# Attention: one VectorE maximum over a pair of score tiles in place of one for each tile

## The chip, the core and the metric

The kernel runs on one core of one Trainium2 chip. The metric is the device time of one execution in microseconds. The times given are of runs without the profiler; the rows come from one profiled execution. Engines are TensorE (PE, its weight loads PEld), VectorE (DVE), ScalarE (ACT), GpSimd (POOL) and SyncE (SP, which starts most DMAs).

## The reference

Three layers in a row, each with a residual: half a mixture-of-experts FFN, attention, half the same FFN again. Input x is 16 batches of 512 tokens of 128 features. The change touches the attention alone:

```python
q = split_heads(lin(x, Wq, bq))          # 16 heads of 8
k = split_heads(lin(x, Wk, bk))
v = split_heads(lin(x, Wv, bv))
rel = rel_emb[r[None, :] - r[:, None] + (MAX_LEN - 1)]
qk = jnp.einsum('bhld,bhrd->bhlr', q, k) / np.sqrt(HEAD_DIM)
qk = qk + jnp.einsum('bhld,lrd->bhlr', q, rel)
att = jax.nn.softmax(qk, axis=-1)
out = jnp.einsum('bhlr,bhrd->bhld', att, v)
out = lin(out.transpose(0, 2, 1, 3).reshape(B, L, D_MODEL), Wo, bo)
```

## The kernel before

`build` emits `ffn`, `attention`, `ffn`; each has one instruction stream for each engine, ordered by semaphores. In the attention a score tile is 128 rows (16 heads by 8 query rows) by 512 keys, one PSUM bank in float32. There are 1024 of them, numbered n: 64 for each of the 16 batches. Two tiles, 2U and 2U+1, make pair U. Three pairs of banks (`psS`, `NPAIR` = 3, `BANKS` = 6) rotate. Sixteen tiles make a group G; a group's softmax output is multiplied with the values together.

What each engine does, in its order:

- **GpSimd** spreads the queries into block form for each pair, once for the keys and once for the relative positions (L1312, L1314), four pairs ahead at most. Once a group it computes the reciprocals of the row sums (L1291) and spreads them (L1293), and multiplies a finished output (L1301).
- **TensorE** runs, at step n, `keys_part(n + 2)` and `rel_part(n)`, each in two halves of 64 rows, interleaved so that the four quadrants of the array work at once. A float32 matmul is two instructions in the profile, so a step is two rounds of four. `keys_part(n)` first writes the bank of tile n; it waits for the exponential of tile n - 6 (semaphore `s_p`, L1364), which frees the bank, and for GpSimd (`s_ex`). `rel_part(n)` adds the relative term and signals `s_sc`. After steps 5, 9, 13 and 17 counted from a group's start (`VAT`) it runs a quarter of the values matmuls of the group before (L1339), the last quarter with L1346, which sums the reciprocals.
- **VectorE** takes, pair after pair, the negated row maximum of each tile of pair U (L1461, into `neg_max`, signal `s_mx`), and then transposes the probabilities of pair U - 1 in one operation over both tiles (L1454, signal `s_tr`), for which it waits until both exponentials are done.
- **ScalarE** takes the exponential of each tile with that maximum as bias and sums the rows (L1487, two instructions in the profile: ACTIVATE and ACTIVATION_READ_ACCUMULATOR; signal `s_p`). At the third tile of a group it copies a finished values block out of PSUM (L1473). Behind each of the first four exponentials of a batch it copies a quarter of the batch's values into `values_diag` (L1500).

The only lines of TensorE that matter to the order are:

```python
                if h == 0:
                    ...
                    wait(pe, (s_p, n - BANKS + 1))
```

Of the kernel before, what the change touches and what calls it, by code (L numbers as in the profile page):

```python
# [14 lines left out]
AX = mybir.AxisListType.X  # L15
# [33 lines left out]
NPAIR = 3  # L49
BANKS = 2 * NPAIR  # L50
# [20 lines left out]
def wait(eng, *pairs):  # L71

    pairs = [(s, v) for s, v in pairs if not (isinstance(v, int) and v <= 0)]
    for _, v in pairs:
        if not isinstance(v, int):
            eng.compute_val(v)  # L76
    for s, v in pairs:
        eng.wait_ge(s, v)  # L78
# [1144 lines left out]
def attention(K):  # L1223

    nc, T, sb, ps, rec, otd = (K[k] for k in ("nc", "T", "sb", "ps", "rec", "otd"))

    with ExitStack() as c:
# [7 lines left out]
        nmx = [sb(c, f"neg_max{s}", [P, 2]) for s in range(NPAIR)]  # L1235
# [9 lines left out]
        psS = [ps(c, f"ps_scores{s}", [P, 2, L]) for s in range(NPAIR)]  # L1245
# [12 lines left out]
        @block.sync  # L1258
        def _(sp):
            def load(b):  # L1260
                q = b % RING
                load_batch(sp, K, b, (KT[q], QA[q], QB[q], VT[q]), s_in[q], range(2 * A8 + 5))

            for b in range(1, RING):
                load(b)
            for b in range(1, B + 1):
                q = (b - 1) % RING
                sp.wait_ge(s_o, b * NG)
                sp.dma_start(otd[b - 1], OT[q][:].rearrange("p a t -> p (a t)")).then_inc(s_ot, 16)
                sp.wait_ge(s_ot, 16 * b)  # L1270
                if b == B - 4:
                    for k in range(4):
                        sp.dma_start(K["Os"][k][:], otd[k]).then_inc(K["s_os"][k], 16)
                if b + 2 < B:
                    sp.wait_ge(s_sc, b * NQ)
                    sp.wait_ge(s_ex, b * NQ)
                    sp.wait_ge(s_we, 4 * b)
                    load(b + 2)
# [167 lines left out]
        @block.vector  # L1446
        def _(dve):
            def transpose(U):

                G, pair = U // (GT // 2), U % (GT // 2)  # L1450
                dve.wait_ge(s_p, 2 * U + 2)
                if pair == 0:
                    wait(dve, (s_pv, G - 1))
                nc.vector.transpose(PT[G % 2][:, :, 2 * pair:2 * pair + 2, :, :].rearrange("p r i h a -> p r (i h a)"),  # L1454
                                    Pr[U % NPAIR][:].rearrange("p i (r x) -> p r i x", x=32)).then_inc(s_tr, 1)

            for U in range(B * NQ // 2):
                for n in (2 * U, 2 * U + 1):
                    dve.wait_ge(s_sc, n + 1)
                    wait(dve, (s_p, n + 1 - BANKS))  # L1460
                    nc.vector.reduce_max(nmx[U % NPAIR][:, n % 2:n % 2 + 1], psS[U % NPAIR][:, n % 2, :], AX, negate=True  # L1461
                                         ).then_inc(s_mx, 1)
                if U >= 1:
                    transpose(U - 1)
            transpose(B * NQ // 2 - 1)
            head(dve)

        @block.scalar
        def _(act):
            def spread_out(G):  # L1470
                wait(act, (s_o, G))
                act.wait_ge(s_pv, G + 1)
                nc.scalar.activation(ri[:], psV[G % 2][:], ACT.Copy).then_inc(s_ri, 1)  # L1473

            for w in W:
                for hh in range(4):
                    nc.scalar.activation(w[:, hh, :, :, :].rearrange("p r k d -> p (r k) d"),
                                         zero[:, 0:HD].unsqueeze(1).broadcast_to([P, KEYS32 * 4, HD]), ACT.Copy).then_inc(s_wz, 1)
            for n in range(B * NQ):
                b, U, G, tt = n // NQ, n // 2, n // GT, n % GT  # L1480
                s = U % NPAIR
                act.wait_ge(s_mx, n + 1)
                if n % 2 == 0:
                    wait(act, (s_tr, U + 1 - NPAIR))
                if tt == 0:
                    wait(act, (s_rr, G - 1))
                nc.scalar.activation(Pr[s][:, n % 2, :], psS[s][:, n % 2, :], ACT.Exp, bias=nmx[s][:, n % 2:n % 2 + 1],  # L1487
                                     accum_out=rs[:, G % 2, tt:tt + 1]).then_inc(s_p, 1)
                if tt == 2 * NORM - 2 and G >= 2:
                    spread_out(G - 2)  # L1490
                k = n % NQ
                if 0 <= k < 4:

                    q = b % RING
                    act.wait_ge(s_wz, 8)
                    wait(act, (s_pv, (b - 1) * NG))
                    act.wait_ge(s_in[q], NIN * (b // RING + 1))
                    p = slice(32 * k, 32 * k + 32)
                    src = VT[q][p, :].rearrange("p (r hh d) -> p hh r d", hh=4, d=HD)
                    nc.scalar.activation(W[b % 2][p, :, :, k, :], src, ACT.Copy).then_inc(s_we, 1)  # L1500
            spread_out(B * NG - 2)
            spread_out(B * NG - 1)
# [49 lines left out]
```

## Time and profile before

| | |
|---|---|
| time without the profiler | 2148.76 us, median of 3 (2144.2 to 2152.46) |
| profiled execution | span 2432.0 us; the profile gives no other time for it |
| busy | PE 85%, DVE 77%, ACT 54%, POOL 51% |
| attention | first reduction 632.9 us, last 1826.0 us after the start of the span |
| mean granted TensorE clock | 0.930 over the span |

The profiled execution is longer than one without the profiler. Its stages, their order and the distances between instructions are what it is read for.

### The profile page before, as it was taken

Reading aid. Unit: us, or ns where it says so; the run is one execution under the profiler, and the core shown is the slowest. Engines: PE = TensorE matmul, PEld = TensorE weight load, DVE = VectorE, ACT = ScalarE, POOL = GpSimd, SP = SyncE. Lnnn points to the kernel's source line nnn. Section 1 sums busy time; section 2 is a strip of 40 time slices with the busy share of each in tenths; the row PEclk is TensorE's granted clock in tenths of the full one; section 3 lists DMA queues with packets and bytes.
Section 4 is the critical chain, followed back from the end, with each engine's and each line's share of the span. In section 5 each row is a group of like instructions: output and inputs, shape, how many; then the busy total and the mean of one; then the engine's idle time right before and its main releaser. Section 6 shows DMA issues by size and latency. Waiting matters only on the chain. (4 is left out here: it accounts for less than half of the span.)

```text
span 2432.0 us, 64005 instructions
## 1 busy us (share of the span) xinstructions
PE 2069.3 (85%) x22860; PEld 1252.4 (51%) x22861; DVE 1884.1 (77%) x4073; ACT 1303.7 (54%) x3174; POOL 1246.9 (51%) x1841
## 2 busy tenths in 40 slices
PE   7555988877899999999999999999996544788891
PEld 4334988863344444444444444444444333788890
DVE  6444655657799999999999999999995443655566
ACT  4332444538666666666666666666663322444450
POOL 3655444443455655565555555655553556444441
PEclk8667999989999999999999999999997767899996
DMA  4223242228501112011110021210003231222217
GB/s 151 68 64 91 91 140 61 61 81 245 141 2 37 37 37 35 8 33 37 37 37 23 16 37 37 54 31 7 7 7 133 78 96 48 70 63 62 61 51 216
DMA packets 168318, 157.30 MB, mean 65 GB/s; under 512 B 52370, under 2 KB 140562, under 8 KB 167506
## 3 DMA queue, kind: packets, MB, share of 16 engines
q1 hardware_dynamic: 148896, 117.75, 18.3%
q0 software_dynamic: 17280, 35.56, 4.3%
q8 instruction: 158, 2.59, 0.4%
q14 instruction: 110, 0.90, 0.1%
q10 hardware_dynamic: 1874, 0.51, 0.1%
HBM read 90.96 MB, written 66.75 MB: 65 GB/s over the span
## 5 line engine op out<-in xcount | busy, mean ns | idle before, releaser
L1379 PE MATMUL ps_scores<-c_relw,stat_rel 64*64 64x512 f32 x4096 | 937.3, 596 | 0.0
L1487 ACT ACTIVATE probs<-ps_scores,neg_max 128x512 f32<-128x512 f32 x1024 | 694.9, 683 | 397.0 <-DVE neg_max L1461 395.8
L1461 DVE TENSOR_REDUCE neg_max<-ps_scores 128x1 f32<-128x512 f32 x1024 | 644.7, 662 | 8.5 <-PE ps_scores L1379 7.5
L1454 DVE STREAM_TRANSPOSE probs_T<-probs 128x1024 f32<-128x1024 f32 x512 | 626.6, 1224 | 0.1
L1367 PE MATMUL ps_scores<-keys,stat_keys 64*64 64x512 f32 x2560 | 588.1, 595 | 0.5 <-ACT probs L1487 0.5
L1379 PEld LDWEIGHTS ps_scores<-c_relw,stat_rel 64*64 64x64 f32 x4096 | 278.5, 132 | 277.9 <-issue 208.6
L1367 PE MATMUL ps_scores<-c_batch,stat_keys 64*64 64x512 f32 x1536 | 352.6, 595 | 4.6 <-POOL stat_rel L1314 2.6
L1339 PEld LDWEIGHTS ps_values<-probs_T,values_diag 128*32 128x32 f32 x8192 | 208.2, 109 | 204.9 <-issue 203.7
L1312 POOL TENSOR_TENSOR stat_keys<-queries_by_head,c_mask 128x128 f32<-128x128 f32 x320 | 151.8, 474 | 312.9 <-PE ps_scores L1379 312.9
L1339 PE MATMUL ps_values<-probs_T,values_diag 128*32 128x128 f32 x8192 | 276.1, 276 | 0.8 <-DVE probs_T L1454 0.8
L1367 PEld LDWEIGHTS ps_scores<-keys,stat_keys 64*64 64x64 f32 x2560 | 171.5, 132 | 122.7 <-issue 112.6
L1487 ACT ACTIVATION_READ_ACCUMULATOR probs<-ps_scores,neg_max 128x1 f32 x1024 | 201.1, 196 | 0.0
L1291 POOL TENSOR_TENSOR row_recip<-row_sum,minus_one 128x16 f32<-128x16 f32 x64 | 185.8, 2903 | 6.7 <-ACT probs L1487 6.7
L1312 POOL TENSOR_TENSOR stat_keys<-c_batch,c_mask 128x128 f32<-128x128 f32 x192 | 91.2, 475 | 186.6 <-PE ps_scores L1379 186.5
L402 POOL DMA_INDIRECT dispatched<-f2d_n,f2d_idx x128 | 122.8, 960 | 119.0 <-DVE f2d_idx L558 82.1
L402 POOL DMA_INDIRECT dispatched<-f1d_n,f1d_idx x128 | 124.7, 974 | 103.4 <-DVE f1d_idx L558 66.7
L408 POOL DMA_INDIRECT expert_out<-f1d_n,f1x_to x94 | 92.1, 980 | 105.2 <-issue 105.2
L1367 PEld LDWEIGHTS ps_scores<-c_batch,stat_keys 64*64 64x64 f32 x1536 | 103.2, 132 | 81.6 <-issue 73.1
L408 POOL DMA_INDIRECT expert_out<-f2d_n,f2x_to x94 | 92.6, 986 | 101.7 <-issue 101.7
L1016 PE MATMUL f1d_bank<-f_Wd,f1d_act 128*128 x852 | 112.2, 282 | 35.7 <-DVE f1d_n L666 20.0
L1314 POOL TENSOR_TENSOR stat_rel<-queries_by_row,c_mask 128x128 f32<-128x128 f32 x320 | 137.6, 430 | 0.0
L674 DVE TENSOR_TENSOR f1d_act<-f1d_bank,f1d_act 128x512 f32<-128x512 f32 x71 | 48.7, 686 | 114.6 <-ACT f1d_act L872 100.1
(305 smaller groups left out, 3894.2 us busy)
## 6 DMA issues: line engine op xcount, KB each, us to landing
c_batch<-dispatched SPq DMA_DIRECT2D x142, 129.0 KB
qkv_record<-f1c_rec SPq DMA_DIRECT2D x16, 768.0 KB, 3.9
c_Os<-expert_out SPq DMA_DIRECT2D x32, 256.0 KB, 4.2
c_batch<-qkv_record SPq DMA_DIRECT2D x24, 256.0 KB
keys<-qkv_record SPq DMA_DIRECT2D x20, 256.0 KB
f1c_Y<-expert_out SPq DMA_DIRECT2D x16, 256.0 KB, 4.2
attn_out_T<-attn_out SPq DMA_DIRECT2D x16, 256.0 KB, 2.0
c_Os<-attn_out_T SPq DMA_DIRECT2D x16, 256.0 KB
```

The costliest lines, as they stand in the source:

```text
L402: pool.indirect_dma_start(xd, bass.IndirectOffsetOnAxis(idx[:, k, t:t + 1], 0), n0[k][s % NR][:, j, :], None).then_inc(s_sc[s % 4], 16)
L408: pool.indirect_dma_start(yd, bass.IndirectOffsetOnAxis(to[y][:, g:g + 1], 0), Ys[y][:, g, :], None).then_inc(s_st[q], 16)
L1016: m = nc.tensor.matmul(xY[:, g, :], xh[q][:, k, g * P:(g + 1) * P], w, start=k == 0 and g == 0, stop=k == FC - 1 and g == NS - 1, skip_gro ...
L1291: nc.gpsimd.tensor_tensor(rr[:, G % 2, :], rs[:, G % 2, :], minus[:], ALU.pow).then_inc(s_rr, 1)
L1312: nc.gpsimd.tensor_tensor(SK[u % NS][:], qk, mk, ALU.mult).then_inc(s_ex, 1)
L1314: nc.gpsimd.tensor_tensor(SR[u % NS][:], qr, mr, ALU.mult).then_inc(s_ex, 1)
L1339: nc.tensor.matmul(psV[G % 2][32 * hh:32 * hh + 32, 0, :, :].rearrange("p t a -> p (t a)"), w[:, hh, r, :, :].rearrange("p k d -> p (k d)" ...
L1367: m = nc.tensor.matmul(out, SK[n // 2 % NS][p, h, :, :].rearrange("p h a -> p (h a)"), KT[q][p, h, :], start=True, stop=False)
L1379: m = nc.tensor.matmul(out, SR[n // 2 % NS][p, h, :, :].rearrange("p h a -> p (h a)"), R[p, w0:w0 + L], start=False, stop=True)
L1454: nc.vector.transpose(PT[G % 2][:, :, 2 * pair:2 * pair + 2, :, :].rearrange("p r i h a -> p r (i h a)"), Pr[U % NPAIR][:].rearrange("p i ...
L1461: nc.vector.reduce_max(nmx[U % NPAIR][:, n % 2:n % 2 + 1], psS[U % NPAIR][:, n % 2, :], AX, negate=True).then_inc(s_mx, 1)
L1487: nc.scalar.activation(Pr[s][:, n % 2, :], psS[s][:, n % 2, :], ACT.Exp, bias=nmx[s][:, n % 2:n % 2 + 1], accum_out=rs[:, G % 2, tt:tt + 1 ...
```

## The change

The two reductions of a pair, each over 512 columns, become one instruction over both tiles, with two results for each row. It waits for the scores of both tiles (`s_sc` at 2U + 2) and for the exponential that last read the second result's place, and signals `s_mx` once. ScalarE waits, for either tile of pair U, for U + 1 signals. The elements reduced are the same.

```diff
             for U in range(B * NQ // 2):
-                for n in (2 * U, 2 * U + 1):
-                    dve.wait_ge(s_sc, n + 1)
-                    wait(dve, (s_p, n + 1 - BANKS))
-                    nc.vector.reduce_max(nmx[U % NPAIR][:, n % 2:n % 2 + 1], psS[U % NPAIR][:, n % 2, :], AX, negate=True
-                                         ).then_inc(s_mx, 1)
+                dve.wait_ge(s_sc, 2 * U + 2)
+                wait(dve, (s_p, 2 * U + 2 - BANKS))
+                nc.vector.reduce_max(nmx[U % NPAIR][:], psS[U % NPAIR][:], AX, negate=True).then_inc(s_mx, 1)
                 if U >= 1:
                     transpose(U - 1)
...
             for n in range(B * NQ):
                 b, U, G, tt = n // NQ, n // 2, n // GT, n % GT
                 s = U % NPAIR
-                act.wait_ge(s_mx, n + 1)
+                act.wait_ge(s_mx, U + 1)
```

## Rows read from the trace of the kernel before

**Rows 1.** Window: its us, busy PE, PEld, DVE, ACT, POOL; clock; DMA share, GB/s.

```profile
1000.00:1100.00 100.00, 100.00 (x1429) 43.07 (x1425) 99.95 (x130) 67.94 (x186) 56.78 (x104) 1.00 0.11 23
```

**Rows 2.** Groups by line: count, busy us, mean ns, idle before.

```profile
L1461 DVE TENSOR_REDUCE neg_max<-ps_scores 128x1 f32<-128x512 f32 x1024 | 644.7, 662 | 8.5 <-PE ps_scores L1379 7.5
L1454 DVE STREAM_TRANSPOSE probs_T<-probs 128x1024 f32<-128x1024 f32 x512 | 626.6, 1224 | 0.1
```

**Rows 3.** Timeline of VectorE: start us, duration us, what; two stretches.

```profile
1080.59 1.25 DVE L1461 TENSOR_REDUCE neg_max<-ps_scores 128x1 f32<-128x512 f32 x2
...
1400.48 1.39 DVE L1461 TENSOR_REDUCE neg_max<-ps_scores 128x1 f32<-128x512 f32 x2
1401.80 1.23 DVE L1454 STREAM_TRANSPOSE probs_T<-probs 128x1024 f32<-128x1024 f32 x1
1402.95 1.25 DVE L1461 TENSOR_REDUCE neg_max<-ps_scores 128x1 f32<-128x512 f32 x2
...
1405.28 1.25 DVE L1461 TENSOR_REDUCE neg_max<-ps_scores 128x1 f32<-128x512 f32 x2
```

**Rows 4.** Timeline of TensorE, same stretch.

```profile
1397.96 1.08 PE L1339 MATMUL ps_values<-probs_T,values_diag 128*32 128x128 f32 x32
...
1400.54 0.59 PE L1379 MATMUL ps_scores<-c_relw,stat_rel 64*64 64x512 f32 x1
...
1402.78 1.08 PE L1339 MATMUL ps_values<-probs_T,values_diag 128*32 128x128 f32 x32
...
1405.14 0.59 PE L1379 MATMUL ps_scores<-c_relw,stat_rel 64*64 64x512 f32 x1
...
1406.86 0.59 PE L1379 MATMUL ps_scores<-c_relw,stat_rel 64*64 64x512 f32 x1
...
1407.39 1.08 PE L1339 MATMUL ps_values<-probs_T,values_diag 128*32 128x128 f32 x32
1408.40 0.64 PE L1367 MATMUL ps_scores<-keys,stat_keys 64*64 64x512 f32 x1
...
1408.88 0.59 PE L1367 MATMUL ps_scores<-keys,stat_keys 64*64 64x512 f32 x1
...
1409.75 0.59 PE L1379 MATMUL ps_scores<-c_relw,stat_rel 64*64 64x512 f32 x1
...
1410.17 0.59 PE L1379 MATMUL ps_scores<-c_relw,stat_rel 64*64 64x512 f32 x1
```

**Rows 5.** Source view of L1461: duration ns min/median/max, first and last start, its waits.

```profile
L1461 DVE TENSOR_REDUCE neg_max<-ps_scores x1024: 641/664/693, 632.9 to 1826.0; 128x1 f32<-128x512 f32 x171
...
  PE ps_scores L1379: 7.5, 2
```

**Rows 6.** Source view of L1367: one of its waits, us and times.

```profile
  ACT probs L1487: 2.8, 7
```

**Rows 7.** Timeline of ScalarE, steady stretch, with the idle time before.

```profile
1403.64 0.69 ACT L1487 ACTIVATE probs<-ps_scores,neg_max 128x512 f32<-128x512 f32 x1 [0.75 <-DVE neg_max L1461]
```

**Rows 8.** Timeline of ScalarE at the start of a batch.

```profile
1081.27 0.69 ACT L1487 ACTIVATE probs<-ps_scores,neg_max 128x512 f32<-128x512 f32 x1 [0.88 <-DVE neg_max L1461]
...
1081.95 0.61 ACT L1500 ACTIVATE values_diag<-c_batch 32x512 f32<-32x512 f32 x1
...
1087.08 0.69 ACT L1487 ACTIVATE probs<-ps_scores,neg_max 128x512 f32<-128x512 f32 x1
```

**Rows 9.** Timeline of TensorE at the start of the same batch.

```profile
1080.31 1.08 PE L1339 MATMUL ps_values<-probs_T,values_diag 128*32 128x128 f32 x32
...
1085.13 1.08 PE L1339 MATMUL ps_values<-probs_T,values_diag 128*32 128x128 f32 x32
...
1087.06 0.59 PE L1367 MATMUL ps_scores<-c_batch,stat_keys 64*64 64x512 f32 x1
...
1088.01 0.64 PE L1379 MATMUL ps_scores<-c_relw,stat_rel 64*64 64x512 f32 x1
...
1089.88 1.08 PE L1339 MATMUL ps_values<-probs_T,values_diag 128*32 128x128 f32 x32
```

## The prediction

> **What bounds the kernel now.** I read five views, in this order. The windows come first: the attention lies between about 630 and 1830 us of the span, TensorE and VectorE are both busy for all of a stretch there, and the granted clock is 1.00, the 2.4 GHz level [rows 1]. The change touches nothing outside. Busy shares do not say which of two full engines leads, since matmuls are pipelined, so I went by pitches, the distance between starts. The groups give the VectorE work of one pair of tiles: two TENSOR_REDUCE and one STREAM_TRANSPOSE [rows 2]. In the timeline of VectorE a pair repeats after 2.32 us (1402.95 to 1405.28), of which the transpose holds the engine for 1.15 (1401.80 to 1402.95) and the two reductions for the other 1.17 [rows 3]. Eight pairs, a group of 16 tiles, would be 18.56 us.
>
> In the timeline of TensorE, a block of values matmuls (L1339) comes after every second pair of score tiles. Its starts lie 4.61 us apart (1402.78 to 1407.39), and 4.82 us apart where the block ends with L1346 (1397.96 to 1402.78) [rows 4]. A group of 16 tiles has three of the first kind and one of the second: 3 x 4.61 + 4.82 = 18.65 us. The source view measures the result: the 1024 reductions start from 632.9 to 1826.0, 1193.1 us or 18.64 per group [rows 5]. So TensorE sets the pace, by a hair: VectorE alone would need 18.56. Two details agree. VectorE's recorded idle is 7.5 us in two waits [rows 5], but once per group a pair of reductions lasts 1.39 instead of 1.25, and starts its second reduction at 1400.48 + 1.39 - 0.66 = 1401.21, which is 0.08 after the matmul from 1400.54 ended (1401.13) [rows 3, 4]. VectorE waited for a score tile. TensorE, by the source view of L1367, waited for ScalarE 2.8 us in all, 7 times [rows 6]. The chain of waits that ended last covers the end of the second FFN alone and says nothing here.
>
> **The change, part by part.** Removed: 512 of 1024 reductions. Two of 128x512 hold VectorE for 1.17 us, 0.585 each; at one element per cycle of a transpose (1.15 for 1024, of which a part is fixed) the 512 elements cost about 0.535, so the fixed part of a reduction is some 0.05. A merged reduction should then hold VectorE for 1.17 - 0.05 = 1.12 us, and show a duration of 0.664 + 0.535 = 1.20 [rows 3, 5]. The trace has no reduction over two tiles. Bounds: no saving at all, 1.17 and 1.25; or a saving of all that a duration has over its elements, 0.664 - 0.535 = 0.13, so 1.04 and 1.12. I take the middle because the pitches measure it. The gain on VectorE is 512 x 0.05 = 26 us, and I book it as zero: VectorE already keeps ahead of TensorE, which covers the saving; without that cover it would be worth up to 26 us.
>
> The Trainium skill, page Perfetto Trace Analysis, section Optimizing Scalar/DVE Operations, gives the fixed overhead of a VectorE access to PSUM as about 125 ns. The trace does not agree: pitches leave about 0.05 us per reduction. By the page's figure the 512 saved overheads would be an estimated 64 us, by the rows 26. The same section says that grouping helps a saturated engine, and that breaking up instructions helps where VectorE causes bubbles on others. The first would favour the change, the second speaks against it; the sums here go by the rows.
>
> Added: two waits in effect. The merged reduction cannot start until the second tile of its pair is scored, and the exponential of the first tile cannot start until both maxima are there. What is queued behind: on VectorE the transpose of the previous pair; on ScalarE both exponentials; and TensorE's matmul into the score bank six tiles on (L1364 waits for the exponential that frees the bank). So I followed three pairs in the rows.
>
> Steady state. Tile 7's scores end at 1405.14 + 0.59 = 1405.73 [rows 4]. Before, the first reduction of tiles 6 and 7 started at 1405.28 [rows 3]; now it waits until 1405.73 + 0.08 = 1405.81. The pair is then 1.12 + 1.15 = 2.27, so that of tiles 8 and 9 starts at 1408.08, where before it was 1405.28 + 2.32 = 1407.60. Its result takes 1.20 and 0.03 to release ScalarE (1402.95 to 1403.64 was 0.69 for a duration of 0.66 [rows 3, 7]): the exponential of tile 8 starts at 1409.31. From the start of an exponential to the matmul that it releases I take 0.93, measured where TensorE did wait: 1087.08 to 1088.01 [rows 8, 9]. So the matmul of tile 14 can start at 1410.24, and TensorE wants it at 1410.17 [rows 4]. It is late by 0.07. As a loop over four pairs: 2.27 + 1.23 + 0.93 + 4.77 (matmul start 1405.57, one pitch of 0.43 after the one at 1405.14, to the end of tile 11's at 1409.75 + 0.59 = 1410.34) + 0.08 = 9.28, against 2 x 4.61 = 9.22. The loop that also holds the block with L1346 takes 2 x 9.28 + 0.21 = 18.77 per group, 0.12 more than TensorE's 18.65. In the first of the four groups of a batch the next term covers it, so 48 groups x 0.12 = **5.8 us**.
>
> Batch starts. At the first four tiles of a batch ScalarE copies a quarter of values_diag behind each exponential (0.61 us for the first), and once the copy L1473. It runs without a gap from the exponential of tile 0 (1081.27) to that of tile 4 (1087.08), 5.81 us [rows 8]. The latter already holds TensorE up: the matmul starts at 1088.01, not at 1087.06 + 2 x 0.43 = 1087.91, and the two blocks around it lie 4.75 apart instead of 4.61 [rows 9]. There is no slack left, and whatever delays tile 0's exponential goes through in full. Now: the odd pair before (tiles -2 and -1) was scored at about 1078.66 (1.71, one pair's four pitches, before tile 1's 1080.37; tile 1's last round starts some 0.53 before the block at 1080.31, as in [rows 4], and ends after 0.59). Its reduction starts at 1078.74, that of tiles 0 and 1 at 1081.01 instead of 1080.59 [rows 3], and tile 0's exponential at 1081.01 + 1.23 = 1082.24 instead of 1081.27 [rows 8]: 0.97 later. Tiles 3 and 4 follow by the same 0.97, the matmul moves from 1088.01 to 1088.98. TensorE loses 0.97 at each of 16 batch starts: **15.5 us**. VectorE's transpose of tiles 2 and 3 also waits for the later exponential of tile 3, but by the same reckoning it ends at 1088.6, as the next pair is scored, and costs nothing more. At the end of the attention the last exponential is half a reduction later: **0.5 us**. The copies, the POOL work and every DMA keep their order and their count.
>
> Sum: 5.8 + 15.5 + 0.5 = 21.8 us slower, on a profiled span of 2432.0 us: 2453.8. The timed median is 2148.8, 283 us less than that span; the profile gives no other time of that execution. The attention runs at the full matmul rate in the profile, so I place that difference in the FFN stages and add the sum unscaled: **2170.6 us**, 1.0% more. With the bounds of the merged reduction: at 1.17 and 1.25 the loop is 9.38, a group 18.97, so 48 x 0.32 = 15.4, and batch starts 16 x 1.07 = 17.1, together with the end 33, or 2182. At 1.04 and 1.12 the loop is 9.12, below TensorE's pace, batch starts are 16 x 0.81 = 13.0, together 13.5, or 2162.
>
> **The rivals.** A: the forecast above, 2162 to 2182.
>
> B: faster. VectorE is what paces the attention. The point that decides: around each block of values TensorE's pitch is longer than 0.43 (0.53 before it, 1406.86 to 1407.39, and 0.48 after it, 1408.40 to 1408.88 [rows 4]). If these 0.15 us per block, 0.60 in the four of a group, were waiting for VectorE and not the change of shape in the array, TensorE could go at 18.05 per group, and VectorE's new 18.16 would set the time. All of the 26 us would come out: 2123. For it: VectorE has hardly any recorded idle, and the page's first rule above is this case. Against it: these gaps have the same size where VectorE is ahead of TensorE and where it lags, no release by VectorE or ScalarE stands beside them, and the late second reduction.
>
> C: no change. The reuse of a bank has more room than I think, because 0.93 holds only for an engine that had stopped, or because ScalarE's queue catches up; only the start and end cost, 1 to 6 us: 2149 to 2155. For it: the steady loop is over by 0.06 alone. Against it: the batch start is at zero slack in the trace.
>
> D: much slower. The reduction over two banks costs more than two single ones, say another 0.1 us per pair: VectorE then needs 8 x 2.42 = 19.36 per group, above TensorE, and 64 x 0.71 = 45 plus the batch starts is some 60: 2210. Nothing in the rows shows it; nothing excludes it.
>
> **How the numbers follow.** A 0.60, B 0.12, C 0.17, D 0.11. The range leaves out B and most of D: 2147 to 2190; A's own is 2162 to 2182. A measurement of this kernel tells about 0.5%, or 10.7 us, from no change. Faster is B, 0.12. Same is C and a little of A's low end, 0.21. Slower is the rest, 0.67.
>
> **What would show it.** In the profile after: 512 reductions of 128x2 from 128x1024 with a duration of 1.20, and 1.12 from start to the transpose; VectorE with idle that TensorE ends, some 0.3 us a pair; ScalarE waiting for it up to 1.4 a pair instead of 0.88 [rows 8]; waits of L1367 for ScalarE, about 1 us at each batch start and below 0.1 elsewhere; blocks of L1339 still 4.61 apart in most places and some 5.7 at batch starts; the attention some 1215 us. Wrong would be: the blocks closer than 4.61 (then B), no waits of L1367 (C), or a duration above 1.25 (D).

## The result and the profile after

The changed kernel takes 2177.39 us (median of 4, 2175.91 to 2177.7) against 2149.24 us (median of 4, 2144.2 to 2152.46): ratio 1.0133, interval 1.012 to 1.0146. It is slower by some 28 us, where 21.8 were forecast.

The groups by line of the changed kernel (count, busy us, mean ns, idle before) and the source views of its reduction (L1460) and of L1367:

```profile
L1485 ACT ACTIVATE probs<-ps_scores,neg_max 128x512 f32<-128x512 f32 x1024 | 695.4, 683 | 423.3 <-DVE neg_max L1460 421.3
L1454 DVE STREAM_TRANSPOSE probs_T<-probs 128x1024 f32<-128x1024 f32 x512 | 629.8, 1230 | 5.9 <-ACT probs L1485 5.9
L1460 DVE TENSOR_REDUCE neg_max<-ps_scores 128x2 f32<-128x1024 f32 x512 | 616.8, 1205 | 40.7 <-PE ps_scores L1379 35.7
```

```profile
L1460 DVE TENSOR_REDUCE neg_max<-ps_scores x512: 1183/1200/1226, 499.1 to 1718.4; 128x2 f32<-128x1024 f32 x171
...
  PE ps_scores L1379: 35.7, 80
```

```profile
  ACT probs L1485: 16.6, 54
```

The change does what it says: 512 reductions, 1.20 us each as forecast. VectorE is less busy, and now waits for scores 80 times (35.7 us) where it waited twice for 7.5 us [rows 5]. TensorE waits for ScalarE 54 times, 16.6 us, where it was 7 times and 2.8 us [rows 6]. Of the 54, 45 lie at the starts of batches 1 to 15 (0.25, 0.17 and 0.46 us at each) and 9 at the start of the attention; none lies in the steady stretch, where the holes are too short to be listed as waits. They show only in the distances between matmuls, below. From the first to the last reduction the attention takes 1718.4 - 499.1 = 1219.3 us. Before it was 1193.1 to the second reduction of the last pair, so some 1192.5 to the first: 26.8 us more. That is nearly all of the 28 us.

The span of the profiled execution before was 2432.0, that of the one after is 2175.4. Windows of the two traces, before the attention, in it, and after it (columns as in [rows 1]), first of the kernel before, then of the changed one:

```profile
0.00:630.00 630.00, 474.56 (x3048) 384.10 (x3049) 357.00 (x1343) 288.05 (x571) 293.14 (x340) 0.88 0.36 109
632.90:1826.00 1193.10, 1190.61 (x16713) 510.32 (x16705) 1191.82 (x1533) 795.03 (x2172) 683.64 (x1221) 1.00 0.14 29
1827.00:2432.00 605.00, 400.85 (x3076) 355.81 (x3073) 334.27 (x1196) 216.85 (x425) 267.18 (x274) 0.84 0.29 88
```

```profile
0.00:496.00 496.00, 434.41 (x3048) 362.88 (x3050) 358.32 (x1343) 291.29 (x572) 297.12 (x342) 0.96 0.46 139
499.10:1719.50 1220.40, 1210.34 (x16716) 522.33 (x16709) 1182.27 (x1022) 796.05 (x2171) 684.67 (x1220) 1.00 0.13 28
1719.50:2175.40 455.90, 372.38 (x3077) 342.96 (x3076) 336.00 (x1197) 220.60 (x427) 270.95 (x274) 0.92 0.39 117
```

The FFN stages of the profiled execution before were longer by 630 - 496 = 134 and 605 - 456 = 149 us, together the 283 by which it exceeds the timed runs; VectorE did the same work in them; the granted clock was 0.88 and 0.84 there, where the second trace has 0.96 and 0.92. What made that execution longer is not shown. The attention was not touched by it: its clock is 1.00, and outside the batch starts its blocks lie the same distances apart as those of e7 below, whose span is 2143.5. So the sum could be added unscaled, as the prediction did.

Now the steady stretch of the changed kernel. The timelines of TensorE, VectorE and ScalarE:

```profile
1018.20 1.08 PE L1339 MATMUL ps_values<-probs_T,values_diag 128*32 128x128 f32 x32
...
1020.56 0.59 PE L1379 MATMUL ps_scores<-c_relw,stat_rel 64*64 64x512 f32 x1
...
1021.05 0.64 PE L1379 MATMUL ps_scores<-c_relw,stat_rel 64*64 64x512 f32 x1
...
1021.53 0.59 PE L1379 MATMUL ps_scores<-c_relw,stat_rel 64*64 64x512 f32 x1
...
1022.92 1.08 PE L1339 MATMUL ps_values<-probs_T,values_diag 128*32 128x128 f32 x32
...
1025.28 0.59 PE L1379 MATMUL ps_scores<-c_relw,stat_rel 64*64 64x512 f32 x1
...
1027.53 1.08 PE L1339 MATMUL ps_values<-probs_T,values_diag 128*32 128x128 f32 x32
```

```profile
1016.60 1.22 DVE L1460 TENSOR_REDUCE neg_max<-ps_scores 128x2 f32<-128x1024 f32 x1 [0.31 <-PE ps_scores L1379]
1017.74 1.23 DVE L1454 STREAM_TRANSPOSE probs_T<-probs 128x1024 f32<-128x1024 f32 x1
1018.90 1.18 DVE L1460 TENSOR_REDUCE neg_max<-ps_scores 128x2 f32<-128x1024 f32 x1
1020.01 1.22 DVE L1454 STREAM_TRANSPOSE probs_T<-probs 128x1024 f32<-128x1024 f32 x1
...
1025.93 1.22 DVE L1460 TENSOR_REDUCE neg_max<-ps_scores 128x2 f32<-128x1024 f32 x1
```

```profile
1020.12 0.69 ACT L1485 ACTIVATE probs<-ps_scores,neg_max 128x512 f32<-128x512 f32 x1 [0.54 <-DVE neg_max L1460]
```

Blocks of values now start 1022.92 - 1018.20 = 4.72 apart and then 4.61. In the longer one there is a hole between two rounds of score matmuls: 1020.56 to 1021.05, 0.49, where [rows 4] has 0.43. The loop can be walked in these rows. The reduction at 1016.60 waited for scores; the next pair's starts 2.30 later (1018.90); its exponential 1.22 after that (1020.12); TensorE goes on 0.93 after that (1021.05); the scores of the odd pair end at 1025.28 + 0.59 = 1025.87, and its reduction starts at 1025.93. That is 9.33 us for four pairs.

The start of a batch, TensorE first, then VectorE, then ScalarE:

```profile
1032.25 1.08 PE L1339 MATMUL ps_values<-probs_T,values_diag 128*32 128x128 f32 x32
...
1037.07 1.08 PE L1339 MATMUL ps_values<-probs_T,values_diag 128*32 128x128 f32 x32
...
1040.84 0.61 PE L1367 MATMUL ps_scores<-keys,stat_keys 64*64 64x512 f32 x1 [0.46 <-ACT probs L1485]
...
1042.72 1.08 PE L1339 MATMUL ps_values<-probs_T,values_diag 128*32 128x128 f32 x32
```

```profile
1032.84 1.19 DVE L1460 TENSOR_REDUCE neg_max<-ps_scores 128x2 f32<-128x1024 f32 x1
```

```profile
1034.06 0.69 ACT L1485 ACTIVATE probs<-ps_scores,neg_max 128x512 f32<-128x512 f32 x1 [0.81 <-DVE neg_max L1460]
...
1039.92 0.69 ACT L1485 ACTIVATE probs<-ps_scores,neg_max 128x512 f32<-128x512 f32 x1
```

ScalarE again runs from tile 0 (1034.06) to tile 4 (1039.92) without a listed wait, in 5.86 us where it was 5.81, and TensorE starts 0.92 after the latter. The exponential of tile 0 starts 1.81 after the block before it (1034.06 - 1032.25), where it was 0.96 (1081.27 - 1080.31 [rows 8, 9]): 0.85 later, and with the 5.86 it is 0.90 at tile 4. The next block (1037.07 to 1042.72) is 5.65 long, where it was 4.75 in [rows 9].

The distances between block starts over the whole attention, read off the timeline of TensorE, repeat from the second batch on to 0.02 us. One batch is 16 blocks:

| kernel | distances in a batch | sum |
|---|---|---|
| before | 4.75, then 4.61 and every fourth 4.82 | 74.72 |
| after | 5.64, then 4.61, 4.72, 4.82, 4.72 in turn | 76.44 |

The difference is 1.72 us per batch: 0.89 at the batch start and 7 x 0.12 in the seven longer blocks. Over the whole attention it adds up as follows. At 14 of the 15 batch starts that have blocks on both sides the long distance grows by 0.89, 12.5 us; at the first of them it grows by only 0.16, since the kernel before already had 5.48 there. The longer blocks, 109 of them, are 13.0 us. From the first reduction to the first block it is 22.80 where it was 21.88, 0.92 more, and the last two blocks lie 2.95 apart where they lay 2.13, 0.82 more. From the first reduction to the last block the attention takes 1223.3 us where it took 1196.1, 27.2 more.

### The profile page after: what moved, and what is told of

Same layout as the page of the kernel before. It is cut to its first block and busy times, and to the rows that moved or that the text cites. A ratio compares the mean times of both kernels' runs of the same rounds, so it can differ in the third digit from the quotient of the medians.

```text
span 2175.4 us, 62984 instructions
## 1 busy us (share of the span) xinstructions
PE 2020.2 (93%) x22860; PEld 1229.9 (57%) x22861; DVE 1876.6 (86%) x3561; ACT 1311.0 (60%) x3174; POOL 1255.1 (58%) x1841
## 3 DMA queue, kind: packets, MB, share of 16 engines
q1 hardware_dynamic: 148896, 117.75, 20.4%
## 5 line engine op out<-in xcount | busy, mean ns | idle before, releaser
L1379 PE MATMUL ps_scores<-c_relw,stat_rel 64*64 64x512 f32 x4096 | 956.7, 599 | 0.0
L1460 DVE TENSOR_REDUCE neg_max<-ps_scores 128x2 f32<-128x1024 f32 x512 | 616.8, 1205 | 40.7 <-PE ps_scores L1379 35.7
L1367 PE MATMUL ps_scores<-keys,stat_keys 64*64 64x512 f32 x2560 | 599.1, 597 | 4.6 <-ACT probs L1485 4.6
L1379 PEld LDWEIGHTS ps_scores<-c_relw,stat_rel 64*64 64x64 f32 x4096 | 285.5, 132 | 255.4 <-issue 193.3
L1367 PE MATMUL ps_scores<-c_batch,stat_keys 64*64 64x512 f32 x1536 | 359.3, 597 | 8.0 <-ACT probs L1485 5.5
L1367 PEld LDWEIGHTS ps_scores<-keys,stat_keys 64*64 64x64 f32 x2560 | 164.2, 131 | 145.9 <-issue 126.9
L1367 PEld LDWEIGHTS ps_scores<-c_batch,stat_keys 64*64 64x64 f32 x1536 | 98.7, 131 | 96.4 <-issue 85.2
L1003 PE MATMUL f1d_bank<-f1x_Xh,f1x_Th 128*128 128x256 f32 x426 | 126.2, 296 | 0.0
L1003 PE MATMUL f2d_bank<-f2x_Xh,f2x_Th 128*128 128x256 f32 x426 | 126.2, 296 | 0.0
L1004 PE MATMUL f1d_bank<-f1x_Xl,f1x_Th 128*128 128x256 f32 x426 | 120.3, 282 | 0.0
```

Source lines behind the costliest of these rows:

```text
L1003: nc.tensor.matmul(dst, wh, Xh[q][:], start=True, stop=False)
L1004: nc.tensor.matmul(dst, wh, Xl[q][:], start=False, stop=False)
L1367: m = nc.tensor.matmul(out, SK[n // 2 % NS][p, h, :, :].rearrange("p h a -> p (h a)"), KT[q][p, h, :], start=True, stop=False)
L1379: m = nc.tensor.matmul(out, SR[n // 2 % NS][p, h, :, :].rearrange("p h a -> p (h a)"), R[p, w0:w0 + L], start=False, stop=True)
L1460: nc.vector.reduce_max(nmx[U % NPAIR][:], psS[U % NPAIR][:], AX, negate=True).then_inc(s_mx, 1)
```

## The experiments

The theory is that TensorE paces the attention, and that the change costs because exponentials come late, which frees score banks late. The rivals are that the merged instruction or a wait on two tiles costs by itself, or that VectorE paces. All ratios are to the kernel before. Between kernels whose blocks lie the same distances apart (e7, e8 and e13 below) the ratios still range from 0.998 to 1.001, so differences under 0.3% are read from the block distances and not from the times. In the traces of the experiments the span outside the attention (less the stretch from the first to the last reduction) ranges from 951 to 958.5 us, though no edit touches it; differences of a few us that the blocks do not have are of that size.

**e1: VectorE waits for the pair, two reductions.**

```diff
-                    dve.wait_ge(s_sc, n + 1)
+                    dve.wait_ge(s_sc, 2 * U + 2)
```

> Two reductions as before, but both wait for the scores of both tiles; ScalarE waits tile by tile as before. Theory (TensorE paces; what costs is an exponential that comes late and so frees a score bank late): in the steady stretch the first exponential of an even pair releases TensorE at 0.68 + 0.69 + 0.93 = 2.30 us after its scores, TensorE needs it at 2.72, so blocks of values matmuls stay 4.61 apart. Only the batch starts are later, by VectorE's 0.3 to 0.45 us each: 5 to 7 us in 16 batches, ratio 1.002 to 1.0035. Rival 1 (the single instruction over two tiles is what costs): no change, 1.000. Rival 2 (any wait for the second tile costs all of the loss): 1.012.

Measured: 2158.92 us, ratio 1.0064 (1.0051 to 1.0078). All blocks are 4.61 and 4.82 but the one at a batch start, 5.35. So there is no steady loss, as expected; the batch start loses 0.60, more than the 0.3 to 0.45 expected. The exponential of tile 0 starts 1.56 after the block's start (1026.04 after 1024.48), in the kernel before 0.96 (1006.55 after 1005.59). VectorE gains only 18.65 - 18.56 = 0.09 us on TensorE in a group, so once it is late it hardly catches up. 16 x 0.60 = 9.6 us; the attention in the trace is 9.0 longer, and the remaining 4 us of the 13 were not located.

**e2: ScalarE waits for the pair, two reductions.**

```diff
-                act.wait_ge(s_mx, n + 1)
+                act.wait_ge(s_mx, 2 * U + 2)
```

> Two reductions as before, started tile by tile; ScalarE waits for both maxima before the first exponential of a pair. Theory: the exponential starts 0.59 later, 0.22 + 1.28 + 0.93 = 2.43 us after the scores against 2.72, so the steady stretch holds 4.61; at each batch start the exponential of tile 0 is 0.59 later and all of it goes to TensorE: 16 x 0.55 = 9 us, ratio 1.004. Rival 1 (the instruction itself): 1.000. Rival 2 (ScalarE's wait alone is the whole loss): 1.012.

Measured: 2157.96 us, ratio 1.0058 (1.0044 to 1.0071). The same picture: 4.61 and 4.82, and 5.35 at the batch start, 0.60 more, against 0.55 expected.

**e3: both waits, two reductions.** Both edits above.

> Both waits of the change, with two reductions of 128x512 in place of one of 128x1024. Theory: the loop over four pairs is 2.35 + 1.28 + 0.93 + 4.82 + 0.06 = 9.44 us against 9.22 for TensorE, so about every other block is 4.83 instead of 4.61, and batch starts lose 1.0: per batch 7 x 0.22 + 1.0 = 2.5, in all 40 us, ratio 1.019, worse than the changed kernel since the merged instruction's saving is missing. Rival 1 (the merged instruction is what costs): near 1.000. Rival 2 (the two waits only add, with no loop): 1.006 to 1.008, the sum of the two runs with one wait each.

Measured: 2191.33 us, ratio 1.0213 (1.0199 to 1.0227), 45 us where 40 were expected. The two waits alone cost 13 and 12 us; together 45. Three blocks of the steady stretch:

```profile
1002.37 1.08 PE L1339 MATMUL ps_values<-probs_T,values_diag 128*32 128x128 f32 x32
...
1007.22 1.08 PE L1339 MATMUL ps_values<-probs_T,values_diag 128*32 128x128 f32 x32
...
1011.86 1.08 PE L1339 MATMUL ps_values<-probs_T,values_diag 128*32 128x128 f32 x32
```

They lie 4.85 and 4.64 apart. A batch is 5.67, then 4.61, 4.85, 4.82, 4.85, 4.64, 4.82, 4.82 and so on, sum 77.40, 2.68 more than before. The loop shows only when both waits are there. The kernel has no merged instruction and is slower than the changed one, so the instruction is not what costs; it wins back 77.40 - 76.44 = 0.96 us per batch.

**e4: less VectorE work, the waits of before.** The maximum is taken over the first 256 of 512 keys.

```diff
-psS[U % NPAIR][:, n % 2, :], AX, negate=True
+psS[U % NPAIR][:, n % 2, 0:L // 2], AX, negate=True
```

> The kernel before with the maximum taken over the first 256 keys of each tile only (the other 256 are left out of the maximum; all else is computed). VectorE works 512 x 2 x 0.27 = 273 us less in the attention. Theory (TensorE paces at 18.65 us per group): blocks stay 4.61 and 4.82 apart, only the 0.14 us at each batch start can vanish, so 0 to 3 us less, ratio 0.9985 to 1.000. Rival (VectorE paces the attention, and gaps around the blocks are waits for it): TensorE goes to 18.05 per group, 64 x 0.6 = 38 us less, ratio 0.982.

Measured: 2140.97 us, ratio 0.9978 (0.9969 to 0.9987), 5 us. The group of its reductions, and a window:

```profile
L1461 DVE TENSOR_REDUCE neg_max<-ps_scores 128x1 f32<-128x256 f32 x1024 | 400.4, 410 | 224.1 <-PE ps_scores L1379 224.1
```

```profile
1000.00:1100.00 100.00, 100.00 (x1432) 42.90 (x1427) 81.94 (x130) 70.34 (x187) 58.05 (x104) 1.00 0.12 23
```

VectorE is now idle 18% of the window and waits 224 us for scores. TensorE's blocks are still 4.61 and 4.82 (18.64 per group); only the 4.75 at batch starts is gone, so a batch is 74.57. In the blocks the work taken from VectorE is worth nothing beyond that: TensorE paces, and the longer rounds around a block are its own.

**e5: the merged reduction over half the keys.** The changed kernel with `psS[U % NPAIR][:, :, 0:L // 2]`.

> The changed kernel, with the maximum over the first 256 keys of each tile only (the other 256 are left out of the maximum): one instruction over both tiles and both of its waits stay, but the exponentials start some 0.6 us earlier. Theory (lateness against TensorE's need is the whole cost): the loop is 9.33 - 0.53 for the reduction itself - 0.4 because VectorE no longer lags, below 9.22, so all blocks are 4.61 and 4.82 and the time is that of the two half-maximum reductions, ratio 0.997 to 1.000. Rival (a wait or an instruction over two tiles costs by itself, whatever its length): 1.010 or more.

Measured: 2153.46 us, ratio 1.0027 (1.0016 to 1.0038). The expectation of 1.000 or less was missed. The steady part of it held: all blocks are 4.61 and 4.82 with both waits in place and an instruction over both tiles. The batch start is 5.12, 0.51 above the 4.61 expected. Timeline of ScalarE there (tiles 0, 2 and 4), and TensorE's wait:

```profile
1023.73 0.69 ACT L1485 ACTIVATE probs<-ps_scores,neg_max 128x512 f32<-128x512 f32 x1 [0.28 <-DVE neg_max L1460]
...
1026.83 0.69 ACT L1485 ACTIVATE probs<-ps_scores,neg_max 128x512 f32<-128x512 f32 x1 [0.49 <-DVE neg_max L1460]
...
1030.01 0.69 ACT L1485 ACTIVATE probs<-ps_scores,neg_max 128x512 f32<-128x512 f32 x1
```

```profile
1030.94 0.61 PE L1367 MATMUL ps_scores<-keys,stat_keys 64*64 64x512 f32 x1 [0.28 <-ACT probs L1485]
```

Tile 0 is early enough, but tile 2 has to wait 0.49 until tile 3 is scored too. ScalarE, whose chain from tile 0 to 4 had no gap in [rows 8], now has one in the middle, and all of it reaches tile 4. It is the same cost (a late exponential where nothing is to spare) by another way than I had put it.

**e6 and e7: the copies spread out**, in the changed kernel and in the one before. The four copies into `values_diag` go behind tiles 1, 5, 9 and 13 of a batch, where ScalarE idles.

```diff
-                k = n % NQ
-                if 0 <= k < 4:
+                k = (n % NQ - 1) // 4
+                if n % 4 == 1 and k < 4:
```

> The changed kernel with the four copies into values_diag behind tiles 1, 5, 9 and 13 of a batch in place of tiles 0 to 3, each behind the second exponential of a pair, where ScalarE idles. Theory (two separate costs, batch starts and the steady loop): the long block at a batch start (5.64) falls to 4.72, the steady pattern stays 4.72, 4.61, 4.72, 4.82; a batch is 74.57 + 8 x 0.11 = 75.5 us against 74.72 before, 16 x 0.75 = 12 us slower than before, ratio 1.005 to 1.006. Rival (one cost that shows itself only where the copies are): ratio 0.998.

> The kernel before with the same spread copies. Theory: the 0.14 us at each batch start and the 0.9 of the first go, every batch is 74.57 us, 3 us less, ratio 0.9985, and the time is that of the half-maximum kernel, since in both TensorE has nothing to wait for. Rival (VectorE paces the attention): no change, 1.000, and above the half-maximum kernel.

Measured: e6 2163.27 us, ratio 1.0071 (1.0056 to 1.0086); e7 2143.87 us, ratio 0.9983 (0.9973 to 0.9994). In e6 the long block is gone; blocks of 4.72 alternate with 4.61 and 4.82, sum 75.51. In e7 a batch is 74.57. So the two terms are separate: e6 keeps the steady one, (75.51 - 74.57) x 16 = 15 us over e7, and 19 us were measured; 5 of the 19 lie outside the attention in the two traces (958.5 against 953.5).

**e8 and e13: merged only in every second pair**, spread copies in both. e8 merges pairs of even number, e13 of odd number; the others keep the two reductions of before.

```diff
+                if U % 2 == 0:          # e13: U % 2 == 1
+                    dve.wait_ge(s_sc, 2 * U + 2)
+                    wait(dve, (s_p, 2 * U + 2 - BANKS))
+                    nc.vector.reduce_max(nmx[U % NPAIR][:], psS[U % NPAIR][:], AX, negate=True).then_inc(s_mx, 1)
+                else:
...
-                act.wait_ge(s_mx, n + 1)
+                act.wait_ge(s_mx, 3 * (n // 4) + (1, 1, 2, 3)[n % 4])   # e13: (1, 2, 3, 3)
```

> Spread copies, and one reduction over both tiles for pairs of even number only; pairs of odd number keep two reductions that start tile by tile. Theory (the loop needs both: VectorE starting the odd pair late, and the exponential of the even pair starting after both maxima): the even pair's exponential comes 0.12 + 1.23 + 0.93 = 2.3 us after its scores against 2.72, no wait, all blocks 4.61 and 4.82, ratio 0.998, although half of the merged reductions are in. Rival (each merged reduction costs its share): half of the loss of the changed kernel with spread copies, 1.003.

> Four blocks per group as before, spread copies, one reduction for pairs of odd number only. Theory (the loop needs the odd pair's late start together with the even pair's late exponential): the even pair starts 0.6 us after its scores and its first exponential releases TensorE at 0.65 + 0.69 + 0.93 = 2.27 against 2.72, so blocks stay 4.61 and 4.82, ratio 0.998, as with even pairs merged. Rival (each merged reduction costs its share): 1.003.

Measured: e8 2146.12 us, ratio 0.9995 (0.9984 to 1.0006); e13 2149.05 us, ratio 1.0006 (0.9997 to 1.0014). In both, every batch is 74.57 with blocks of 4.61 and 4.82, as in e7. Half of the merged reductions cost the attention nothing in either place: the loop needs the odd pair's late start and the even pair's late exponential. The times lie 2 and 5 us above e7 with equal blocks. In the traces first to last reduction is 1190.0, 1190.1 and 1190.0 (e8, e13, e7) and the rest of the span 954.7, 957.1 and 953.5, so that difference is outside the attention; its cause is not known.

**e9, e10 and e12: the values in two blocks of twice the length per group** (`VAT = (9, 17)`), spread copies in all. TensorE changes its array shape half as often. e9 has two reductions, e10 the merged one everywhere, e12 the merged one for U mod 4 = 0 and 3 only.

> Two reductions, spread copies, and the values matmuls in two blocks per group (after steps 9 and 17) in place of four, so that TensorE changes its array shape half as often. Theory: TensorE needs 18.65 - 2 x 0.15 = 18.35 us per group, now less than VectorE's 18.56, so VectorE paces: 64 x 0.09 = 5 us less than with spread copies alone, ratio to the kernel before 0.996; the starts of eight matmuls pairs lie 9.28 apart. Rival (a block twice as long starves VectorE, three pairs of banks do not cover it): slower than spread copies alone, 1.000 or more.

> The changed kernel (all pairs in one reduction) with spread copies and two blocks of values per group. Theory (an exponential that comes late holds TensorE): the loop over four pairs that holds a long block is 2.30 + 1.22 + 0.93 + 3.6 + 2.0 + 0.06 = 10.1 us against TensorE's 9.07, some 20.4 per group, so 64 x 1.6 = 100 us slower than the kernel before, ratio near 1.045. Rival (with TensorE relieved VectorE paces, and the merged reduction saves what it promised): VectorE at 18.2 per group, ratio 0.985.

> Two blocks of values per group, spread copies, and one reduction over both tiles only for the pairs U with U mod 4 = 0 or 3, whose exponentials release no score bank that TensorE wants behind a long block; the others keep two reductions. Theory: no loop holds TensorE, VectorE needs 18.36 per group and TensorE 18.35, so 64 x 0.28 = 18 us less than the kernel before, ratio 0.992: a version better than both kernels. Rival (merged reductions cost wherever they are): above the version with two blocks and no merging. Third: VectorE still waits at the long blocks: between 0.992 and 0.998.

Measured: e9 2146.03 us, ratio 0.9992 (0.9983 to 1.0); e10 2271.68 us, ratio 1.0581 (1.0568 to 1.0595); e12 2141.59 us, ratio 0.9971 (0.996 to 0.9982).

e10 sets the two views furthest apart: either VectorE paces once TensorE is relieved, or TensorE is held by exponentials more than ever. It was 123 us slower, where the theory had 100. Its blocks are 10.20 and 10.42 apart, 20.62 per group; the loop was put at 10.1, and the group at 20.4. Timelines of VectorE and of TensorE, the matmuls that waited:

```profile
1006.24 1.23 DVE L1460 TENSOR_REDUCE neg_max<-ps_scores 128x2 f32<-128x1024 f32 x1 [1.05 <-PE ps_scores L1379]
```

```profile
1008.42 0.61 PE L1367 MATMUL ps_scores<-c_batch,stat_keys 64*64 64x512 f32 x1 [0.52 <-ACT probs L1485]
1010.68 0.61 PE L1367 MATMUL ps_scores<-c_batch,stat_keys 64*64 64x512 f32 x1 [0.31 <-ACT probs L1485]
1012.56 1.95 PE L1339 MATMUL ps_values<-probs_T,values_diag 128*32 128x128 f32 x64
```

VectorE and TensorE wait for each other in turn. In e9 the blocks are 9.29 and 9.35 apart, 18.64 per group as before and not the 18.56 expected, and the ratio is 0.9992 and not 0.996. VectorE, then ScalarE, then TensorE, in its trace:

```profile
1002.42 1.32 DVE L1461 TENSOR_REDUCE neg_max<-ps_scores 128x1 f32<-128x512 f32 x2
...
1004.81 1.25 DVE L1461 TENSOR_REDUCE neg_max<-ps_scores 128x1 f32<-128x512 f32 x2
...
1021.06 1.32 DVE L1461 TENSOR_REDUCE neg_max<-ps_scores 128x1 f32<-128x512 f32 x2
```

```profile
1005.50 0.69 ACT L1487 ACTIVATE probs<-ps_scores,neg_max 128x512 f32<-128x512 f32 x1 [0.67 <-DVE neg_max L1461]
```

```profile
1006.43 0.64 PE L1379 MATMUL ps_scores<-c_relw,stat_rel 64*64 64x512 f32 x1
```

VectorE hardly stops here: seven pairs of a group take 2.32 each (1004.81 to 1021.06 is 16.25), and the one with a pair of reductions of 1.32 takes 2.39. TensorE now waits, and goes on 0.93 after the exponential (1005.50 to 1006.43). So in e9 it is VectorE that paces, as expected; what it loses to 18.56 is the 0.07 in one pair of a group, whose cause was not followed. e12 has 9.16 and 9.35, 18.51 against 18.36 expected, and a ratio of 0.9971 against 0.992. So merging half of the pairs wins 0.13 per group here. e12 is 0.3% faster than the kernel before and clearly faster than the changed one; that it is faster than e7 is not shown by the times, whose intervals overlap. In e12 a wait for an exponential is left too:

```profile
996.07 0.69 ACT L1492 ACTIVATE probs<-ps_scores,neg_max 128x512 f32<-128x512 f32 x1 [0.87 <-DVE neg_max L1466]
```

```profile
996.99 0.61 PE L1367 MATMUL ps_scores<-c_batch,stat_keys 64*64 64x512 f32 x1
```

TensorE goes on 0.92 after its start, and 0.60 after the round before it (from 996.39), where a round takes 0.43. I had left that pair (before the block with L1346) out of the account.

## Why the prediction was right, and where it was off

The time lies in the range, and the two places of the loss, batch starts and the loop over four pairs, are the ones that were named. One was put too high (15.5, measured 12.7) and the other too low (5.8, measured 13), so the sum, 21.8 against 28, is nearer than the loop's term had earned: in part that is luck.

- **What paces.** The reading of the pitches, TensorE at 18.65 per group and VectorE at 18.56, was right: with VectorE's work cut (e4) TensorE keeps 4.61 and 4.82, and with TensorE's work cut (e9) VectorE goes on at 2.32 a pair. Rival B falls with e4; the longer rounds at a block (0.53 and 0.48) stay where VectorE idles. B's price was also too small by its own figures: (18.65 - 18.16) x 64 is 31 us and not 26.
- **The saving on VectorE** was 1.17 - 1.12 = 0.05 a pair and measured 1.17 - 1.11 = 0.06 (1018.90 to 1020.01). It was covered, as booked. By e3 against the changed kernel it is worth (77.40 - 76.44) x 16 = 15 us there, since it shortens the loop that TensorE waits in. The 125 ns of the Trainium skill, Perfetto Trace Analysis, Optimizing Scalar/DVE Operations, is about twice what is saved here; it is near what the durations differ by, 2 x 0.664 - 1.20 = 0.13. The same section of the Trainium skill gives its advice to break up instructions that cause bubbles on other engines for a Scalar or Vector engine that is not saturated, a condition that the prediction left out. Here VectorE was busy for 1191.8 of 1193.1 us, so the condition was not met; the merged reduction does cause such bubbles all the same.
- **Batch starts**, 15.5 us forecast. The trace has 0.89 at 14 of them and 0.16 at the first, 12.7 us; the 0.92 before the first block of all may be counted with them. The exponential of tile 0 is 0.85 later against its block and not 0.97. That is less by the 0.12 of the longer blocks ahead, in which TensorE, too, came later; this reading is argued from the sizes alone. The mechanism is shown by e6: with the copies moved, the long block is gone.
- **The steady loop**, 5.8 us forecast, 13 measured. This term was mis-sized. The step that failed is "As a loop over four pairs: ... = 9.28"; the trace has 2.30 + 1.22 + 0.93 + 4.82 + 0.06 = 9.33. A reduction that had waited holds VectorE for 1.14 and not 1.11 (1016.60 to 1017.74), and a round of TensorE's that had waited is 0.48 and not 0.43 long (1021.05 to 1021.53). Rates of engines that never stopped were used for engines that now do. (The reduction with its transpose is then 2.30 and not 2.27, and the stretch from the released matmul to the end of the odd pair's scores 4.82 and not 4.77.) Two such loops and 0.21 give 18.87 per group, 0.23 over 18.65 and not 0.12, 11 us in 48 groups. The other 2 us are in the first group of each batch, which the prediction took as covered by the batch start: it has one longer block too. A margin of 0.06 cannot be sized when each of its terms is known to 0.03.
- **The end**, 0.5 us forecast: the last distance between blocks is 0.82 longer.
- **The signs** held in the main: duration 1.20, waits of 0.25 + 0.17 + 0.46 = 0.88 for ScalarE at a batch start, blocks of 5.65 there, the attention 1219 where 1215 was said. Two did not: VectorE's idle is 35.7 us over 512 pairs, 0.07 a pair and not 0.3, and the blocks are 4.61 in only one place of four.
- Rival C (more room in the banks) falls with the waits of L1367; the 0.93 from an exponential's start to the matmul it releases was found again at 0.93 and 0.92 (after), 0.93 (e5 and e9) and 0.92 (e12). Rival D falls with the duration of 1.20.

## What to carry to other kernels

Merging two operations on an engine that is a hair below the pace of another saves nothing there, and it moves the first result to the end of the merged operation and the start to the last input: follow both to the engine that reuses the buffer, in microseconds, before counting overheads saved. Two such delays may each cost the steady stretch nothing and close a loop together (13 and 12 us alone, all at batch starts and outside the blocks; 45 together), so add up the loop against the pace of the bound engine and look for the place with no slack left, here the start of each batch. Where half of the pairs had slack, merging those alone cost the attention nothing (e8, e13). And a wait too short to be listed can still cost: 13 of the 28 us stood in no list of waits, only in the distances between matmuls.

## What was not expected of the hardware

Two engines were slower on the instruction after a wait, and the profile shows it. In the changed kernel a 128x1024 reduction to two results holds VectorE for 1.14 us after a wait and 1.11 without one (medians of 142 and 352 reductions; durations 1.22 and 1.18). A round of four 64x64 matmuls over 512 columns of float32 takes TensorE 0.48 us after a wait (three of its four; the released one 0.45) and 0.43 without one, at a granted clock of 1.00 in both. For TensorE the wait is not the only thing that goes with it: the round after each block of values takes 0.48 in the kernel before, too (1408.40 to 1408.88 [rows 4]), where TensorE had not waited. Why is not shown.
